# The front of a gated-linear-attention layer: halves of 256 tokens, small weights without repeats, another order of loads and products

### Which function is being tuned?

```python
xn = layernorm(x)
q, k, v = xn @ Wq, xn @ Wk, xn @ Wv             # 256, 256, 512 columns
gk = log_sigmoid(xn @ gk_w1 @ gk_w2 + gk_b2) / 16.0   # rank 16
# 4 heads, chunks with a running state H; b = cumsum of gk within the chunk
o = (q*exp(b)*scale) @ H + tril((q*exp(b)*scale) @ (k*exp(-b)).T) @ v
H = exp(b_last) * H + (k*exp(b_last - b)).T @ v
o = o / rms(o) * g_norm_w
x = x + (o * silu(xn @ Wg)) @ Wo
x = x + gelu(layernorm(x) @ U1 @ V1 + b1) @ U2 @ V2 + b2
```

### What was edited?

- Tokens are loaded, transposed and multiplied with w1 by halves of 256: the high gate product of a half follows its transposes. For the own tokens, so does the high product with wk. The remainder products stay whole.
- The small weights are sent without repeats (w1 16 columns, w2 apart as 16 rows). w1 is repeated by the operation that splits it; w2 by a product on TensorE with a repeated identity, whose result ACT copies twice.
- The first own pair is loaded ahead of wk, the second after it.
- The remainder of wk is made by DVE instead of POOL; the second own pair is normalised by DVE instead of ACT.
- The products of zeros are 17 + 4 + 3 + 3 instead of 20 + 1.
- Several groups of each engine's list change places, as the diff shows.

```diff
@@ -49,13 +49,13 @@
 SCALE = float(dk) ** -0.5
 
 
-W1_AT, W2_AT = 0, KC * LOW
-ZB_AT = W2_AT + DK
+W1_AT = 0
+ZB_AT = KC * R
...
@@ -76,11 +76,11 @@
 
 
         pack = sb("pack", P, SMALL)
-        w1 = pack[:, W1_AT:W2_AT].rearrange("p (k g r) -> p k g r", k=KC, g=1).to_broadcast([P, KC, GROUPS, LOW])
-        w2 = pack[:, W2_AT:ZB_AT]
+        w1 = pack[:, W1_AT:ZB_AT].rearrange("p (k g r) -> p k g r", k=KC, g=1)
+        w2_rows, w2, spread = sb("w2_rows", R, DK), sb("w2", P, DK), sb("spread", R, P // R, R)
         gate_bias, norm_w = pack[:, ZB_AT:NW_AT], pack[:, NW_AT:SMALL]
 
-        w1_split, w2_split = sb("w1_split", P, KC, GROUPS, LOW, dtype=F32R), sb("w2_split", P, DK, dtype=F32R)
+        w1_split, w2_split = sb("w1_split", P, KC, 2 * GROUPS, R, dtype=F32R), sb("w2_split", P, DK, dtype=F32R)
         raw = {"wk": sb("wk", P, KC, DK), "wq": sb("wq", P, KC, DK), "wv": sb("wv", P, KC, DV), "wg": sb("wg", P, KC, DV),
...
@@ -213,18 +214,19 @@
 
         @block.sync
         def _(sp):
-            def load_tokens(g, src):
+            def load_tokens(g, src, hs):
                 n = NT // len(x_in[g])
-                for h, arrived in enumerate(x_in[g]):
+                for h in hs:
                     js = slice(h * n, (h + 1) * n)
-                    sp.dma_start(x[g][:, js, :], src[:, js, :]).then_inc(arrived, 16)
+                    sp.dma_start(x[g][:, js, :], src[:, js, :]).then_inc(x_in[g][h], 16)
 
             def load(name, dst, src):
                 sp.dma_start(dst, src).then_inc(in_of[name], 16)
 
-            load_tokens(PRE, x_pre)
+            load_tokens(PRE, x_pre, range(NT))
+            load_tokens(OWN, x_own, (0,))
             load("wk", raw["wk"][:, :, :], wk_d)
-            load_tokens(OWN, x_own)
+            load_tokens(OWN, x_own, (1,))
             load("wq", raw["wq"][:, :, :], wq_d)
             load("wv", raw["wv"][:, :, :], wv_d)
             load("wg", raw["wg"][:, :, :], wg_d)
...
@@ -281,14 +283,14 @@
             pool.wait_ge(rstd_done[PRE], 2)
             pool.wait_ge(xn_done[PRE], NT)
             pool.wait_ge(w2_hi, 1)
+            pool.wait_ge(w2_taken, 1)
             for group in range(1, GROUPS, 2):
                 rows = slice(group * LOW, (group + 1) * LOW)
                 pool.tensor_tensor(w2_split[rows, :], w2[rows, :], w2_split[rows, :].bitcast(F32), ALU.subtract).then_inc(w2_lo, 1)
             pool.wait_ge(w2_lo, GROUPS // 2)
             norm_rstd(OWN, (0, 1))
             norm_rstd(OWN, (2, 3))
-            pool.wait_ge(shift_done, 2)
-            weight_lo("wk")
+            pool.wait_ge(xn_rest, 2)
             weight_lo("wq")
             pool.wait_ge(after_done, MC)
             weight_lo("wv")
...
@@ -322,10 +324,11 @@
         def _(act):
             act.preload_act_table_set("softplus")
             act.dma_start(pack[:, :], small).then_inc(in_of["small"], 16)
-
-            def take_xT(g):
-
-                for i in range(len(XT_BANKS[g])):
+            act.dma_start(w2_rows[:, :], w2_d).then_inc(in_of["w2"], 16)
+
+            def take_xT(g, bs):
+
+                for i in bs:
                     act.wait_ge(xT_ps[g], i + 1)
                     normed, t = normed_T(g, i)
                     act.activation(xT_p[g][0][:, :, t], normed, ACT.Copy).then_inc(xT_hi[g], 1)
...
@@ -389,21 +392,24 @@
                 act.activation(flat(split[name][0][:, :, :]), flat(raw[name][:, :, :]), ACT.Copy).then_inc(hi_of[name], 1)
 
             act.wait_ge(in_of["small"], 16)
-            act.activation(w1_split[:, :, :, :], w1, ACT.Copy).then_inc(w1_hi, 1)
-            act.activation(w2_split[:, :], w2, ACT.Copy).then_inc(w2_hi, 1)
+            act.activation(w1_split[:, :, :, :], w1.to_broadcast([P, KC, 2 * GROUPS, R]), ACT.Copy).then_inc(w1_hi, 1)
             act.activation(neg_bias[:, :], gate_bias, ACT.Copy, scale=-1.0).then_inc(neg_done, 1)
+            take_xT(PRE, (0,))
+            act.wait_ge(w2_ps, 1)
+            act.activation(w2_split[:, :], banks[W2_BANK][:, 0:DK], ACT.Copy).then_inc(w2_hi, 1)
+            act.activation(w2[:, :], banks[W2_BANK][:, 0:DK], ACT.Copy).then_inc(w2_taken, 1)
+            weight_hi("wk")
+            take_xT(PRE, (1,))
+            norm((0, 1))
+            take_low(PRE)
             act.activation(norm_scale[:, :], norm_w, ACT.Copy, scale=float(dv) ** 0.5).then_inc(norm_scaled, 1)
-            weight_hi("wk")
-            take_xT(PRE)
-            norm((0, 1))
-            norm((2, 3))
-            take_low(PRE)
+            take_xT(OWN, (0,))
             weight_hi("wq")
-            take_xT(OWN)
+            take_xT(OWN, (1,))
             act.wait_ge(neg_done, 1)
             soft_gates(PRE)
+            take_low(OWN)
             weight_hi("wv")
-            take_low(OWN)
             soft_gates(OWN)
             act.preload_act_table_set("exp_and_others")
             act.wait_ge(after_zero, 1)
...
@@ -412,14 +418,14 @@
                 act.activation(e_after[:, m, :], after[:, m, 0:T], ACT.Exp, scale=-1.0 / GATE_NORM).then_inc(e_after_done, 1)
             act.wait_ge(after_zero, 2)
             for m in range(MC):
+                take_values(m)
                 act.wait_ge(cum_done, 2 * NT * (m + 1))
                 act.activation(enb[:, m, :, :], cum[:, m, :, :], ACT.Exp, scale=1.0 / GATE_NORM).then_inc(enb_done, 1)
-                take_values(m)
                 act.activation(eb[:, m, :, :], cum[:, m, :, :], ACT.Exp, scale=-1.0 / GATE_NORM).then_inc(eb_done, 1)
+            take_values(2)
             for b in range(2):
                 act.wait_ge(kh_tok_ps, b + 1)
                 act.activation(flat(kh_tok[0][:, 2 * b:2 * b + 2, :]), banks[KH_TOK_BANK[b]][:, :], ACT.Copy).then_inc(kh_tok_hi, 1)
-            take_values(2)
             take_values(3)
             act.preload_act_table_set("silu_and_others")
             weight_hi("v1")
...
@@ -515,24 +521,28 @@
                     dve.tensor_tensor_scan(cum[:, m, j, MID + 1:], ones, g[:, MID:], 0.0, ALU.mult, ALU.add).then_inc(cum_done, 1)
                     dve.tensor_tensor_scan(cum[:, m, j, MID - 1::-1], ones, g[:, MID - 1::-1], 0.0, ALU.mult, ALU.subtract).then_inc(cum_done, 1)
 
+            dve.wait_ge(consts, 1)
+            dve.tensor_copy(spread[:, :, :], ident[0:R, 0:R].rearrange("p (g r) -> p g r", g=1).to_broadcast([R, P // R, R])).then_inc(spread_done, 1)
             norm_moments(PRE, (0, 1))
+            dve.wait_ge(w1_hi, 1)
+            dve.tensor_tensor(w1_split[:, :, 1::2, :], w1.to_broadcast([P, KC, GROUPS, R]), w1_split[:, :, 1::2, :].bitcast(F32), ALU.subtract).then_inc(w1_lo, 1)
+            norm(PRE, (0, 1), 1, xn_done[PRE])
             norm_moments(PRE, (2, 3))
-            norm(PRE, (0, 1), 1)
-            dve.wait_ge(w1_hi, 1)
-            dve.tensor_tensor(w1_split[:, :, :, R:], w1[:, :, :, R:], w1_split[:, :, :, R:].bitcast(F32), ALU.subtract).then_inc(w1_lo, 1)
-            norm(PRE, (2, 3), 2)
-            rest_xT(PRE, (0,))
+            norm(PRE, (2, 3), 2, xn_done[PRE])
             norm_moments(OWN, (0, 1))
-            rest_xT(PRE, (1,))
+            rest_xT(PRE, (0, 1))
+            norm_shift((0, 1), 1)
             norm_moments(OWN, (2, 3))
-            norm_shift((0, 1), 1)
-            norm_shift((2, 3), 2)
+            dve.wait_ge(hi_of["wk"], 1)
+            dve.tensor_tensor(flat(split["wk"][1][:, :, :]), flat(raw["wk"][:, :, :]), flat(split["wk"][0][:, :, :]).bitcast(F32),
+                              ALU.subtract).then_inc(lo_of["wk"], 1)
             low_rest(PRE)
+            norm(OWN, (2, 3), 2, xn_rest)
             rest_xT(OWN, (0, 1))
             dve.wait_ge(consts, 1)
-            for m in range(MC):
-                scan_after(m)
+            scan_after(0)
             low_rest(OWN)
+            scan_after(1)
             dve.tensor_copy(flat(xn_split[0][:, :, :]), flat(xn[PRE][:, :, :])).then_inc(xn_hi, 1)
             weight_hi("wg")
             for m in range(MC):
...
@@ -652,9 +662,9 @@
                 dve.wait_ge(x2b_done, j + 1)
                 dve.tensor_tensor(res[:, j, :], banks[FF_BANK[j]][:, 0:D], x2b[:, j, :], ALU.add).then_inc(res_done, 1)
 
-            for m in range(MC):
-                decayed(m)
-            keys_rest()
+            decayed(0)
+            keys_rest((0, 1))
+            decayed(1)
             hidden_bias()
             hidden_lo()
             mask(0)
...
                     for k in range(KC):
                         at = (k * n + j % n) * P
                         t = nc.tensor.transpose(banks[XT_BANKS[g][j // n]][:, at:at + P], xn[g][:, j, k * P:(k + 1) * P], ident[:, :])
                     if j % n == n - 1:
                         t.then_inc(xT_ps[g], 1)
 
-            def gate_low(g):
-
-
-
+            def gate_low_part(g, part, h):
+
+                n = T // len(XT_BANKS[g])
+                t = slice(h * n, (h + 1) * n)
+                for k in range(KC):
```

(108 more changed lines are left out.)

### What did one profiled run look like?

One profiled execution on the slowest core, in us unless ns is written; L12 is line 12 of the kernel. 1 busy time (PEld: TensorE's weight loads), 2 busy tenths in 40 slices (PEclk: granted clock), 3 DMA queues, 4 the chain that ended last, 5 costly groups with the idle time before them and its releaser, 6 DMA issues.

```text
span 77.3 us, 1352 instructions; the slowest of 8 cores (75.1 to 77.3 us)
## 1 busy us (share of the span) xinstructions
PE 69.7 (90%) x480; PEld 58.4 (75%) x480; DVE 48.2 (62%) x121; ACT 42.3 (55%) x99; POOL 28.3 (37%) x52
## 2 busy tenths in 40 slices
PE   4999457977999999999999999999999999999940
PEld 4999334736788888798899898788997987677620
DVE  0060669418979999998170889397996894140460
ACT  5040053599738997899860005998429347548000
POOL 5604158766074039920000000887025306920000
PEclk9999999999999999999999999999999999999999
DMA  0856999999700000000000000000000000000043
GB/s 3 232 141 155 269 307 282 335 354 193 176 11 0 8 0 4 4 4 0 0 8 0 0 0 0 0 0 0 8 0 0 0 0 0 0 8 0 0 144 128
DMA packets 3111, 5.37 MB, mean 69 GB/s; under 512 B 352, under 2 KB 1888, under 8 KB 3104
## 3 DMA queue, kind: packets, MB, share of 16 engines
q1 hardware_dynamic: 2960, 5.11, 23.6%
q10 hardware_dynamic: 144, 0.17, 0.7%
HBM read 4.75 MB, written 0.52 MB: 68 GB/s over the span
## 4 chain that ended last, share of the span: by engine, by line
PE 73%; DVE 6%; ACT 2%; POOL 1%; issue 1%; POOLq 0%
PE bank L739 8%; PE bank L696 5%; PE bank L832 5%; PE bank L917 5%; PE bank L698 5%; PE bank L697 5%; PE bank L872 4%; PE bank L790 4%; PE bank L907 3%; PE bank L842 3%; PE bank L808 3%; PE bank L887 3%; PE bank L925 3%; PE bank L859 2%; PE bank L908 2%; PE bank L850 2%
## 5 line engine op out<-in xcount | busy, mean ns | idle before, releaser
L930 PE MATMUL bank<-zeros 128*128 128x128 f32 x42 | 7.8, 369 | 1.1 <-POOL zeros L246 1.1
L930 PEld LDWEIGHTS bank<-zeros 128*128 128x128 f32 x42 | 7.6, 282 | 1.1 <-POOL zeros L246 1.1
L363 ACT ACTIVATE sq<-bank 128x128 f32<-128x128 f32 x16 | 4.2, 292 | 7.5 <-PE bank L842 7.4
L307 POOL TENSOR_TENSOR meansq<-ssq,eps_sum 128x4 f32<-128x4 f32 x4 | 0.8, 202 | 15.5 <-ACT sq L363 15.5
L474 DVE BATCH_NORM_STATS2 stats_pre<-x_pre 128x6 f32<-128x256 f32 x4 | 1.7, 419 | 7.1 <-DMA x_pre<-x_pre_dram 7.1
L619 DVE SCALAR_TENSOR_TENSOR gate<-bank,rrms,gate 128x128 f32<-128x128 f32 x16 | 4.5, 345 | 1.9 <-POOL rrms L309 1.3
L597 DVE COPY_PREDICATED probs<-causal,bank 128x512 f32<-128x512 uint32 x4 | 2.7, 734 | 4.5 <-PE bank L832 2.5
L907 PE MATMUL bank<-lowT_own,v_hi 128*128 128x256 f32 x16 | 4.2, 298 | 0.0
L309 POOL TENSOR_TENSOR rrms<-meansq,neg_half 128x4 f32<-128x4 f32 x4 | 4.0, 1008 | 0.3
L872 PE MATMUL bank<-wo,wg 128*128 128x256 f32 x16 | 4.1, 380 | 0.0
L832 PE MATMUL bank<-vals,probs 128*128 128x128 f32 x32 | 4.1, 281 | 0.0
(11 more groups left out here) (177 smaller groups left out, 208.5 us busy)
## 6 DMA issues: line engine op xcount, KB each, us to landing
x_pre<-x_pre_dram SPq DMA_DIRECT2D x4, 128.0 KB, 3.6
x_own<-x_own_dram SPq DMA_DIRECT2D x2, 256.0 KB, 7.3
wv<-wv_dram SPq DMA_DIRECT2D x1, 512.0 KB, 8.8
wg<-wg_dram SPq DMA_DIRECT2D x1, 512.0 KB, 10.6
wo<-wo_dram SPq DMA_DIRECT2D x1, 512.0 KB, 10.3
v<-v_dram SPq DMA_DIRECT2D x1, 512.0 KB, 12.4
out<-x_pre SPq DMA_DIRECT2D x4, 128.0 KB, 1.9
wk<-wk_dram SPq DMA_DIRECT2D x1, 256.0 KB, 6.8
```

The lines of the kernel that those rows point to most:

```text
L363: s = act.activation(sq[:, hh, e], banks[SCORE_BANK[pair][hh]][:, e], ACT.Square, accum_out=ssq[:, j, 2 * m + hh:2 * m + hh + 1])
L930: mm(banks[WARM_BANK][:, 0:P], zeros[:, :], zeros[:, :], start=True, stop=True)
```

### What were the times without the change?

| what | before |
|---|---|
| time, three runs | median 79.92 us (78.72 to 80.35) |
| profiled execution: its own time | 79.08 us |
| its span, slowest core (all cores) | 77.3 us (75.1 to 77.3) |
| granted TensorE clock, all cores | 0.994 to 1.0 |
| PE / PEld busy | 69.7 us (90%) / 58.4 us (75%) |
| DVE / ACT / POOL busy | 48.2 (62%) / 42.3 (55%) / 28.3 us (37%) |
| small weights: size, issue to landing | 161.5 KB, 3.6 us |
| wk: size, issue to landing | 256 KB, 6.8 us |
| x_pre (each of 4) / x_own (each of 2) | 128 KB, 3.6 us / 256 KB, 7.3 us (medians) |

### What was predicted before the run?

TensorE was taken to set the time from the first projection to the last tiles, the front counting by how early it hands over work. 0.3 + 0.9 + 0.2 = 1.4 off 79.9 gave 78.5 us, range 77.2 to 80.2.

### Faster or slower?

The kernel now needs 1.1% less time.

The changed kernel takes 78.10 us (median of 20 runs, 77.74 to 85.25), the kernel before 79.19 us (median of 20 runs, 78.38 to 80.35). The ratio is 0.9892 with a 95% interval of 0.9869 to 0.9916: 1.1% faster, some 0.85 us. The ratios leave out runs far above the others of their kernel, as that of 85.25 us, in which the four cores of one die had a lower clock. The median of 79.92 that stood before the prediction was of three runs.

A forecast was written before the change was run, and what follows sets the result against it.

The forecast's parts named there:

- largest term: TensorE's wait for the low-rank gates, to be filled by wk's low product and the second own transposes: 0.9 us saved.
- The first half's gate product in the idle time: Front, ahead of the first projection at 12.57 us: about half of the two high products' 0.64 us moves there, 0.3 saved.
- The smaller loads: Small load falls from 161.5 KB to some 35 KB, which may bring the fourth preceding tile sooner: 0.2 us, an estimate.
- The vector and scalar chains must come forward by the same microsecond: Later part: reorderings move nothing by themselves, TensorE hardly waiting there, but these chains must start earlier by the same amount.
- The way to slower: Own pair's 256 KB ahead of wk: up to 2.1 us, delaying ScalarE's wk and second-half copies; kernel would take 80.6 us.

### Why the prediction held, and where its sum was off

**Main cause.** The kernel is faster because TensorE no longer stands idle for 0.9 us ahead of the gates' second product: the low product of wk now runs in that time. With that exchange alone in the old kernel the time fell from 78.72 to 78.22 us (ratio 0.992); with it alone undone in the new kernel the ratio to before rose from 0.989 to 1.002, the whole gain, and TensorE stood idle again, now for the norm of the second own pair (0.6 to 1.2 us). The prediction had this as its largest term, 0.9 us, and the range (77.2 to 80.2) holds the 78.10. That 78.5 lies so near to 78.10 is in part luck: it is 1.4 off a median of 79.9 from three runs, which 20 runs put at 79.19. The forecast gain was 1.75%, the measured one 1.1%. Alone the exchange brings 0.6 rather than 0.9, because the next product (the own tokens with wk) waits for ScalarE's copies (on core 3 of that run they end at 16.42 us and it starts at 16.57); in the whole change the own pairs are taken apart, and no such wait is left.

**The first half's gate product in the idle time, 0.3 us.** The prediction moved this product into the idle time ahead of the first projection. It was wrong as to place, and no run shows the 0.3 by itself. On the slowest core the first projection starts at 12.57 us in both kernels. ScalarE's second copy, for which it waits, ended 0.31 us earlier (12.12 instead of 12.43), but the second half's gate product, at 12.26, now stands between the two. What is saved shows behind it, where only the remainder products of the gate are left (0.47 us from 13.49, in place of 0.94 from 13.58 to 14.52). With everything changed but the exchange the ratio was 1.002, so halves and loads together gain nothing without it.

**The smaller loads, 0.2 us.** The prediction expected the fourth preceding tile a little sooner. Under-sized within the whole change, and the wrong tile. With the old loads put back the ratio went from 0.989 to 0.996, about 0.5 us, since TensorE then waited up to 1.3 us (core 6) for the first pair's norm, not for the fourth tile. With loads and exchange alone the ratio was 0.996, no better than the 0.992 of the exchange alone; there ScalarE's copies of w2 held up the first projection, and in seven of eight executions the slowest core had lost part of its granted clock.

**"The vector and scalar chains must come forward by the same microsecond."** This is the step that failed, and the main reason why 1.4 off became 0.85. VectorE's product that makes the decayed keys started at 28.27 us on the slowest core before and at 28.43 after: it did not come forward at all. TensorE came forward by 1.2 us at the wv products (26.26 to 25.06), where it then had to wait 0.5 us for wv's remainder. POOL starts that remainder only behind VectorE's second scan, which now stands behind the own tokens' gates in VectorE's list: at 22.16 us instead of 21.74. What held VectorE's own chain back lies in two copies that it makes beside that subtraction of POOL's. Before (core 3):

```profile
21.74 2.40 POOL L265 TENSOR_TENSOR wv_lo<-wv,wv_hi 128x1024 fp32r<-128x1024 f32 x1 [2.77 <-DVE after L507]
...
22.82 1.88 DVE L536 CAST xn_pre_hi<-xn_pre 128x1024 fp32r<-128x1024 f32 x1
...
24.62 0.68 DVE L469 CAST wg_hi<-wg 128x1024 fp32r<-128x1024 f32 x1
```

After (core 6):

```profile
21.99 0.67 DVE L546 CAST xn_pre_hi<-xn_pre 128x1024 fp32r<-128x1024 f32 x1
...
22.16 2.75 POOL L267 TENSOR_TENSOR wv_lo<-wv,wv_hi 128x1024 fp32r<-128x1024 f32 x1 [4.08 <-DVE after L513]
...
22.58 2.89 DVE L475 CAST wg_hi<-wg 128x1024 fp32r<-128x1024 f32 x1
```

In both kernels the copy that starts within POOL's subtraction is the long one, and it ends 0.56 us behind it (24.70 against 24.14 before, 25.47 against 24.91 after). VectorE came to the two copies 0.83 us earlier (21.99 instead of 22.82), but took 3.40 us for them instead of 2.40, and so the scans of the own gates behind them start at 25.39 instead of 25.22. The Trainium skill ("SBUF — State Buffer", Who interferes with whom) says that GpSimd and a VectorE copy in its two-port mode exclude each other for a whole instruction and the later one blocks; the 2.89 against 0.68 us agrees, though the cast taken out of POOL's way was not tried, so this part of the cause is argued from the rows. Taking TensorE's wait away (first wv tile without the remainder) left the ratio at 0.989: TensorE's weight loads waited 0.6 and 0.5 us later on for VectorE and ScalarE. So the limit is their chains, not that wait.

**The way to slower.** The prediction feared that the own pair, now loaded ahead of wk, would set back ScalarE's copy of wk by 2.1 us and with it the copy of the second half. The copy of wk started at 9.79 us instead of 9.50 on the slowest core, and at 9.13 to 10.65 over all cores instead of 7.02 to 9.50, less than feared; on four cores ScalarE did wait for wk, for 0.3 to 1.2 us. The second half's copy stood at 11.52, not at 12.2, and TensorE was still busy with zeros then, so none of this reached it. With loads and exchange alone TensorE did wait 0.7 to 1.5 us for that copy, but on seven of eight cores because ScalarE made its copies of w2 first and not because wk was late. A chain of that kind was real, then; the late wk as its cause was not.

**What the prediction had no term for.** The metric is the slowest of eight cores. In the profiled executions their spans lay 2.2 us apart before (75.1 to 77.3), by when the tiles arrived, and 0.9 us after (75.3 to 76.2). The filled list, zeros included, gives up the early cores' lead: a mean over cores of 76.3 against 75.8, and 1.1 us off the slowest.

A second thing sets cores apart that neither of these two executions shows: a lost granted clock. In the 35 executions of the kernel before that the experiments were compared with, 65 of 280 cores had a granted clock below 0.98 over the span. Their mean span was 76.7 us, that of the others 76.0, 31 of the 35 executions had at least one of them, and in 20 it was the slowest core. In the 18 of the changed kernel none of 144 was. The ten products of zeros between the front's real ones go with that: without them it was 20 of 48 cores; with them, but with the old loads or the old order, none of 80 each.

So the rest of the change works differently from the exchange. With everything but the exchange, a core took 76.5 us in the mean and the slowest 77.0; the kernel before, on the same chip, 76.2 and 77.0. The rest makes the average core slower and the slowest no slower. Parts of it save time within the change (the loads 0.5 us, the ten zeros 0.3), so other parts cost some; which ones, no run shows, as halves and reorderings were not taken alone. The exchange alone took 75.5 in the mean and 76.3 for the slowest, with 7 of 56 cores at the lower clock.

### What carries over to other kernels?

When one engine waits for a short chain on two others, look for work in its own fixed list whose inputs are ready, and put it ahead: here two lines exchanged were most of the gain. A gain on the limiting engine is kept only if the chains that feed it later also come forward; compare the start times of their next deliveries, not only the waits shown, since these move. Where the slowest of many cores counts, look at each core: what is paced by arrivals differs by core, what is paced by the list does not, and one profiled execution need not show a loss that most executions have.

### What did the hardware show that I had not expected?

- Without the ten products of zeros between the front's real ones, four of eight cores lost part of the granted clock. On core 2 TensorE was busy for 1.15 and 1.22 us of 2 each, and then the clock stood at 0.50 from 12 to 14 us; about 0.9 us were lost. Core 0 of the same kernel, busy for 1.69 and 1.22, kept 1.00, but so did a core of the kernel before that was busy for 0.93 and 1.22. Those ten products, some 2 us of TensorE's time, made the kernel faster by about 0.3 us (ratio 0.989 with them, 0.993 without).
- The first products of zeros run slower than later ones, though the granted clock reads 1.00 throughout. The changed kernel, windows of core 3 (us, PE busy, PEld busy, granted clock, DMA share, GB/s):

```profile
4.00:5.00 1.00, 1.00 (x7) 1.00 (x6) 1.00 1.30 115
5.00:6.00 1.00, 1.00 (x11) 1.00 (x10) 1.00 0.52 104
```

  On core 7 it is still 7 per us from 6 to 7 us. The same 34 instructions (17 products) therefore end up to 1.1 us apart (first transposes at 6.79 and 7.88 us), and that, no longer the loads, is the larger part of what sets the cores apart in the changed kernel. Why the pace rises when it does, the rows don't show.
- A VectorE copy of 128x1024 took 2.89 us when it started 0.42 us into a GpSimd subtraction, 1.88 us when it started 1.08 us into one, and 0.68 us without one; both long ones ended 0.56 us behind the subtraction.
